# A routed expert layer behind cross attention: gate products in four column groups, routing weights made in the first expert pass, a shift moved to GpSimd, new orders of the dense steps

### What does this kernel compute?

```python
def _L0_xattn_ref(encoder_seq, decoder_seq, Wq, bq, Wk, bk, Wv, bv, ln_gamma, ln_beta):
    q = (decoder_seq @ Wq.T + bq).reshape(B, T_dec, N_HEADS, D_HEAD)
    k = (encoder_seq @ Wk.T + bk).reshape(B, T_enc, N_HEADS, D_HEAD)
    v = (encoder_seq @ Wv.T + bv).reshape(B, T_enc, N_HEADS, D_HEAD)
    kv = jnp.einsum('bthd,bthe->bhde', k, v)
    att = jnp.einsum('bqhd,bhde->bqhe', q, kv) * scale
    return layer_norm(att.reshape(B, T_dec, D_MODEL) + decoder_seq, ln_gamma, ln_beta)

def _L0_ffn_ref(tokens, gate_w, expert_w, expert_b):
    weights = jax.nn.softmax(jnp.einsum('bsh,eh->bse', tokens, gate_w), axis=-1)
    top2_w, top2_idx = jax.lax.top_k(weights, 2)
    y = jax.nn.relu(jnp.einsum('nh,edh->ned', flat, expert_w) + expert_b[None, :, :])
    sel = jnp.take_along_axis(y, flat_idx[:, :, None], axis=1)
    out = jnp.sum(sel * flat_w[:, :, None], axis=1)

x = x + _L0_xattn_ref(ctx_1024, _layernorm(x, axis=-1), ...)
x = x + _L0_ffn_ref(_layernorm(x, axis=-1), ...)
```

### Which lines change?

The gate product of a batch was four matmuls with the activations as weights and 16 moving columns (two tiles by two chunks of 128 features, accumulated by chunk). Now four matmuls take the gate weights, padded to 32 columns, as weights, each in a column group of its own, with the 128 tokens moving; their results, one for each tile and chunk, are copied by ScalarE, and a fifth matmul transposes them back and adds the chunks. The scores and the two greatest of them, with the inverse deviation, now travel in the row, which grows from 264 to 282 values; the score gaps, exps, sums and both routing weights are made in the first expert pass, for four tiles at once (two for each of the first two pairs). The shift of x1 is computed by one GpSimd instruction in place of two of ScalarE. In the dense steps TensorE, ScalarE and VectorE do their parts in another order. The rows of the second bins keep their 520 values.

```diff
-ROW = D + 8
+RSTD_COL = W0_COL
+FACTS = 8
+SCORE_COL = D + FACTS
+TOP_COL = SCORE_COL + E
+ROW = TOP_COL + 2
+ROW_PITCH = TOP_COL + 8
 FULL = D + ROW
+SUMMED = 2 * D + FACTS
...
+def weight_group(i, j):
+
+    return i * (PAIRS // 2) + j // 2
+
+
+def tiles_of_group(i, j):
+
+    return slice(2 * j - 2, 2 * j + 1, 2) if mixed_pair(i, j) else slice(2 * j - 2, 2 * j + 2)
...
+        wg_centred = sb("wg_centred", [P, KC, QUAD])
+        add_halves = sb("add_halves", [P, NT, E])
+        logits_t = sb("logits_t", [P, P])
...
+        ps_lt = ps_q[0][:, S:S + P]
...
+            quads = ident[:].rearrange("p (t c e) -> p t c e", t=NT, c=KC)
+            done(pool.tensor_tensor(add_halves[:], quads[:, :, 0, 0:E], quads[:, :, 1, 0:E], ALU.add))
...
+            def shift_of_x1(b):
+
+                pool.wait_ge(s_rstd[2], b.times(1, 1))
+                pool.tensor_tensor(rows[:, b.buf(4), :, S_COL], sigma[:], st[:, 2, b.buf(2), :, 1],
+                                   ALU.subtract).then_inc(s_shift, 1)
...
+                if p.exists():
+                    shift_of_x1(p)
...
-                    if f.c < NB - 1:
-                        pool.wait_ge(s_w0, f.times(1, 1))
-                        pool.tensor_tensor(r[:, :, W1_COL], r[:, :, W0_COL], exps[:, :, E + 1], ALU.mult).then_inc(s_w1, 1)
...
+            def gate_halves(b):
                 pe.wait_ge(s_h2t, b.times(1, 1))
-                pe.wait_ge(s_m, (b + 2).times(1, 1) if (b + 2).exists() else NB)
-                if b.c >= NB - 2:
-                    pe.wait_ge(s_sc, b.c)
-                elif b.c == 0:
+                if b.c >= 1:
+                    pe.wait_ge(s_lt, (b - 1).times(1, 1))
+                else:
                     pe.wait_ge(s_gfold, 1)
+                    pe.wait_ge(s_const, 1)
+                pe.wait_ge(s_q, (b + 2).times(2, 1) if (b + 2).exists() else 2 * NB)
                 for t in range(NT):
                     for c in range(KC):
-                        mm = pe.matmul(logits[:, t, :], h2_t[:, c, t, :], wg_centred[:, c, :],
-                                       start=(c == 0), stop=(c == KC - 1))
-                mm.then_inc(s_pg, 1)
+                        at = (t * KC + c) * QUAD
+                        mm = pe.matmul(ps_lt[at:at + QUAD, :], wg_centred[:, c, :], h2_t[:, c, t, :],
+                                       start=True, stop=True, tile_position=(0, at))
+                mm.then_inc(s_pgt, 1)
+
+            def gate(b):
+                pe.wait_ge(s_lt, b.times(1, 1))
+                pe.wait_ge(s_m, (b + 2).times(1, 1) if (b + 2).exists() else NB)
+                if b.c >= 1:
+                    pe.wait_ge(s_sc, (b - 1).times(1, 1))
+                pe.matmul(logits.rearrange("p t e -> p (t e)"), logits_t[:], add_halves[:].rearrange("p t e -> p (t e)"),
+                          start=True, stop=True).then_inc(s_pg, 1)
...
+                if s.exists():
+                    transpose_h(s)
                 if (s - 1).exists():
                     attend(s - 1)
                 if draining:
                     keep_warm(ps_kv, WARM_ATTEND if s.c == NB else WARM_GATE)
+                if (s - 3).exists():
+                    gate(s - 3)
                 if s.exists():
-                    transpose_h(s)
                     project_kv(s)
                     project_q(s, 0)
-                if (s - 3).exists():
-                    rank_tokens(s - 3)
                 if (s - 2).exists():
                     transpose_h2(s - 2)
                     if draining:
                         keep_warm(ps_kv, WARM_H2)
+                if (s - 3).exists():
+                    rank_tokens(s - 3)
                 if s.exists():
                     multiply_ktv(s)
                     project_q(s, 1)
@@ -876,7 +920,7 @@
                     sum_gate_columns(s)
                     start_ranks()
                 if (s - 2).exists():
-                    gate(s - 2)
+                    gate_halves(s - 2)
...
+                of = rstd[:, n, b.buf(2), :]
                 if n == 2:
+                    if b.c >= 4:
+                        act.wait_ge(s_row[b.buf(4)], (b - 4).uses(4, 32))
                     act.activation(sigma[:], lnv[:, n, :], ACT.Exp, scale=0.5)
-                act.activation(rstd[:, n, b.buf(2), :], lnv[:, n, :], ACT.Exp, scale=-0.5).then_inc(s_rstd[n], 1)
+                    of = rows[:, b.buf(4), :, RSTD_COL]
+                act.activation(of, lnv[:, n, :], ACT.Exp, scale=-0.5).then_inc(s_rstd[n], 1)
...
+            def copy_logit_halves(b):
+                act.wait_ge(s_pgt, b.times(1, 1))
+                if b.c >= 1:
+                    act.wait_ge(s_pg, (b - 1).times(1, 1))
+                act.activation(logits_t[:], ps_lt, ACT.Copy).then_inc(s_lt, 1)
...
+                    copy_logit_halves(f)
                 if s.exists():
                     copy_h_t(s)
                 if s.c == 0:
                     context_head(Batch(1))
-                if b.exists():
-                    shift_of_x1(b)
-                    shift_x1(b)
                 if nxt.exists():
                     inverse_root(0, nxt)
-                if f.exists():
-                    gate_exps(f)
+                if b.exists():
+                    inverse_root(2, b)
+                    shift_x1(b)
                 if p.exists():
                     inverse_root(1, p)
+                if s.exists():
+                    copy_q(s, 0)
                 if b.exists():
                     copy_h2_t(b)
-                if s.exists():
-                    copy_q(s, 0)
-                    copy_q(s, 1)
                 if nxt.exists():
                     normalise_x(nxt)
+                if s.exists():
+                    copy_q(s, 1)
...
+            def gap_exps(tiles, gapped, count):
+
+                many = len(range(tiles.start, tiles.stop, tiles.step or 1))
+                act.wait_ge(gapped[0], count)
+                act.activation(exps[:, 0:many], gaps[:, 0:many], ACT.Exp).then_inc(gapped[1], 1)
...
+                        if first_trip(i) and j == 1:
+                            act.wait_ge(s_weight0, 2 * 4)
+                        else:
+                            act.wait_ge(s_weight, 4 * weight_group(i, j))
...
+                    if k == 0 and j % 2 == 1:
+                        gap_exps(tiles_of_group(i, j), (s_gap, s_exp), weight_group(i, j))
...
@@ -1323,50 +1361,39 @@
                     centre_gate()
                 if s.c == SUM_STEP:
                     bias_less_sums()
+                if nxt.exists():
+                    dve.wait_ge(s_x[nxt.buf(4)], nxt.uses(4, 16))
+                    moments(0, nxt, x_sb[:, nxt.buf(4)])
                 if b.exists():
                     dve.wait_ge(s_x1, b.times(NT, NT))
                     moments(2, b, x1[:, b.buf(2)])
-                if f.exists():
-                    copy_scores(f)
-                if nxt.exists():
-                    dve.wait_ge(s_x[nxt.buf(4)], nxt.uses(4, 16))
-                    moments(0, nxt, x_sb[:, nxt.buf(4)])
-                if f.exists():
-                    dve.wait_ge(s_sc, f.times(1, 1))
-                    top_values(f)
-                if f.exists():
-                    dve.wait_ge(s_top, f.times(1, 1))
-                    top_indices(f)
-                    score_gaps(f)
                 if p.exists():
                     add_attention(p)
                 if f.exists():
-                    mark_experts(f)
+                    copy_scores(f)
                 if p.exists():
                     dve.wait_ge(s_att, p.times(1, 1))
                     moments(1, p, att)
+                if f.exists():
+                    top_values(f)
+                if nxt.exists():
+                    mean_shift(0, nxt)
+                if f.exists():
+                    top_indices(f)
+                    mark_experts(f)
                 if s.exists():
                     if s.c == 0:
                         dve.wait_ge(s_bkv, 16)
                     add_kv_bias(s)
-                if nxt.exists():
-                    mean_shift(0, nxt)
-                if f.exists():
-                    pick_ranks(f)
                 if p.exists():
                     scale(p)
                 if f.exists():
-                    sum_exps(f)
+                    pick_ranks(f)
+                    place(f)
                 if s.exists():
                     if s.c == 0:
                         dve.wait_ge(s_mask, 1)
                     mask_ktv(s)
-                if f.exists():
-                    invert_sums(f)
-                    place(f)
-                    first_weights(f)
-                if f.c == NB - 1:
-                    second_weights(f)
                 if p.exists():
                     finish_x1(p)
...
+            def score_gaps(tiles, gapped):
+
+                many = len(range(tiles.start, tiles.stop, tiles.step or 1))
+                best = D + TOP_COL
```

(87 more changed lines are left out.)

35 lines of the change are left out of this document (17 added, 18 removed).

### What does the profiler show before the change?

How to read it: one execution, slowest core, us unless ns; L and a number is a source line. 1 busy time by engine, 2 the same in 40 slices (tenths; PEclk the granted TensorE clock), 3 DMA queues, 4 the chain that set the end, 5 groups by cost and what they waited for, 6 DMA issues and landing times.

```text
span 825.3 us, 20749 instructions
## 1 busy us (share of the span) xinstructions
PE 743.7 (90%) x5453; PEld 653.4 (79%) x5454; DVE 671.3 (81%) x2291; ACT 586.9 (71%) x1683; POOL 579.5 (70%) x774
## 2 busy tenths in 40 slices
PE   8999999999999999999999998877886999998860
PEld 5887888888888888888886687867885799997750
DVE  5999999999999999999998788758766467665540
ACT  5988999999899999998995366545543466665530
POOL 6585777777777767766666377777777377777776
PEclk9999999999999999999999999999988999999995
DMA  7798548888878787788891699999986999999622
GB/s 236 158 253 237 158 124 229 201 201 226 245 201 238 224 260 231 228 271 266 264 290 54 193 335 325 315 313 310 318 298 232 327 403 404 405 373 320 199 103 102
DMA packets 130575, 207.76 MB, mean 252 GB/s; under 512 B 34719, under 2 KB 62879, under 8 KB 130487
## 3 DMA queue, kind: packets, MB, share of 16 engines
q1 hardware_dynamic: 101415, 123.43, 46.1%
q0 software_dynamic: 28784, 83.02, 32.8%
q10 hardware_dynamic: 288, 0.27, 0.1%
HBM read 93.14 MB, written 109.33 MB: 245 GB/s over the span
## 4 chain that ended last, share of the span: by engine, by line
PE 39%; DVE 24%; issue 13%; POOL 9%; DMA 8%; SPq 4%; ACT 3%; DVEq 0%; POOLq 0%; ACTq 0%
POOL out_rows L724 7%; PE ps_q L803 7%; DMA row_in<-bins 4%; PE ps_att L771 3%; DVE y L1290 3%; PE ps_mg L825 3%; DVE scaled L1277 3%; DVE st L1180 3%; DMA bins<-row_in,put_at 3%; DVE att L1257 2%; PE ps_mg L791 2%; DVE kv L1263 2%; PE ps_h2t L813 2%; POOL bins L724 2%; PE ps_q L924 2%
## 5 line engine op out<-in xcount | busy, mean ns | idle before, releaser
L698 POOL DMA_INDIRECT bins<-rows x128 | 129.5, 1012 | 69.9 <-POOL rows L689 47.9
L724 POOL DMA_INDIRECT bins<-row_in,put_at x135 | 131.1, 971 | 53.2 <-issue 35.5
L724 POOL DMA_INDIRECT out_rows<-y,put_at x135 | 130.9, 969 | 52.6 <-issue 36.3
L803 PE MATMUL ps_q<-h_t,wq 128*128 128x256 f32 x512 | 131.7, 379 | 1.3 <-ACT h_t L1055 1.3
L803 PEld LDWEIGHTS ps_q<-h_t,wq 128*128 128x128 f32 x512 | 91.8, 189 | 14.8 <-ACT h_t L1055 1.7
L1180 DVE BATCH_NORM_STATS2 st<-y 128x6 f32<-128x512 f32 x128 | 89.6, 701 | 5.2 <-DMA y<-in_x 3.1
L924 PE MATMUL ps_q<-we_head,row_head 128*128 x288 | 87.8, 305 | 3.8 <-DVE row_rest L1470 3.6
L585 POOL TENSOR_TENSOR c_rest<-c_sb,c_head 128x240 fp32r<-128x240 f32 x64 | 47.8, 748 | 58.2 <-DVE y L1290 56.0
L673 POOL TENSOR_TENSOR y<-y,beta_sb 128x512 f32<-128x512 f32 x64 | 85.2, 1332 | 0.8 <-DVE y L1290 0.8
L1125 ACT ACTIVATE ps_q<-ps_q,row_in 128x256 f32<-128x256 f32 x128 | 52.0, 444 | 42.0 <-PE ps_q L926 42.0
L926 PE MATMUL ps_q<-we,row_head 128*128 x288 | 81.5, 283 | 0.0
(11 more groups left out here) (216 smaller groups left out, 2326.6 us busy)
## 6 DMA issues: line engine op xcount, KB each, us to landing
bins<-zeros SPq DMA_DIRECT2D x35, 1024.0 KB, 5.4
row_in<-bins SPq DMA_DIRECT2D x136, 260.0 KB, 2.7
row_in<-bins SPq DMA_DIRECT2D x134, 132.0 KB
y<-in_x SPq DMA_DIRECT2D x64, 256.0 KB
c_sb<-in_ctx_t SPq DMA_DIRECT2D x64, 120.0 KB, 2.8
we<-in_we_t SPq DMA_DIRECT2D x8, 512.0 KB, 5.5
we<-be_dram POOLq DMA_DIRECT2D x8, 512.0 KB, 7.1
we<-row_in POOLq DMA_DIRECT2D x8, 512.0 KB, 5.7
```

The costliest lines, as they stand in the source:

```text
L698: pool.indirect_dma_start(out=bins[0], in_=r[:, t, :], out_offset=bass.IndirectOffsetOnAxis(ap=r[:, t, POS_COL:POS_COL + 1].bitcast(I32), ...
L724: pool.indirect_dma_start(out=bins[1] if k == 0 else out, in_=row_in[:, t, :] if k == 0 else y[:, t, :], out_offset=bass.IndirectOffsetOnA ...
L803: mm = pe.matmul(ps_q[dc][:, 0:S], wq[:, c, dc * P:(dc + 1) * P], h_t[:, c, :, :], start=(c == 0), stop=(c == KC - 1))
```

### How long did it take before?

| what | value |
|---|---|
| time, median of 3 runs | 828.24 us (827.19 to 831.0) |
| profiled execution, time and span | 827.02 us, span 825.3 us |
| PE busy | 743.7 us, 90% of the span |
| PEld busy | 653.4 us, 79% |
| DVE busy | 671.3 us, 81% |
| ACT busy | 586.9 us, 71% |
| POOL busy | 579.5 us, 70% |
| DMA | 207.76 MB, mean 252 GB/s |
| mean granted TensorE clock | 0.973 |

### What happened to the run time?

The edit cost 1.1% of the run time.

The changed kernel takes 837.02 us (median of 6 runs, 832.24 to 841.27) against 827.31 us (6 runs, 827.03 to 831.0). The ratio is 1.0107, with a 95% interval of 1.0069 to 1.0144: it is slower by about 1%. The profiled execution took 836.25 us, span 834.5 us.

The account below looks back on a forecast made before the run. TensorE was taken to set the dense part's pace, with VectorE nearly as full. From 828 us, less 23 in the dense part, plus 8 in the first pass, came 813; predicted 814 us, between 798 and 836, faster 0.72.

Parts of the forecast that it names:

- 23 us gained in the dense part: Dense part: the shorter gate takes 0.37 us from each of about 62 steps, 23 us in all.
- 8 us lost in the first expert pass: First expert pass: some 4 us for its opening stretch, perhaps 4 us for longer rows and the wait on weights.
- Four small VectorE operations and an exp cost about 0.8 us a group, and most of it falls into idle time.: First expert pass: weight work costs about 0.8 us for every two pairs; after the opening, VectorE's idle time takes most.
- The opening of the pass stretches by some 4 us.: First pass, 470 to 500 us: VectorE is busy 27.23 of 30 us, so added weight work lengthens it some 4 us.
- The longer rows and the wait of the weighting add perhaps 4 us.: First expert pass: longer rows, at DMA share 0.88 to 0.98, and each weighting's wait on its weights add perhaps 4 us.
- The four column groups run side by side, and the gate falls from 0.97 to 0.6 us.: Dense step, TensorE: gate is about one full product, one more adding halves, and small weight loads, 0.6 us by estimate.
- rival of 853 us: Dense part: column groups run one after another, gate 1.25 us instead of 0.97, adding 17 us; slower had chance 0.19.
- other form, near 838 us: Dense part: column groups overlap by half, but the chain through GpSimd and the copies stalls the step; slower 0.19.
- stall by GpSimd and the copies: Dense step: the chain through GpSimd and the copies stalls it, part of the case near 838 us; slower 0.19.
- That takes 0.37 us from each step.: Dense part: the gate's fall from 0.97 to 0.6 us shortens each of about 62 steps by 0.37 us.
- VectorE is nearly as full as TensorE, so its step must shrink too.: Dense part, 150 to 350 us: VectorE busy 196.57 us, so a shorter TensorE step counts only if VectorE's shrinks too.

### Why was the prediction wrong?

It forecast 814 us, faster by 14, from 23 us gained in the dense part and 8 us lost in the first expert pass. The kernel became 1.1% slower (827.31 to 837.02 us), outside the range.

Two terms of the sum were mis-sized, and together they make the 23 us between forecast and result. The dense part gave 7.3 us instead of 23, which is 15.7 us too little. The first pass cost 16.5 us instead of 8, which is 8.5 us too much.

**The main cause of the slow-down is a hand-over in the first expert pass.** The sum had only a part of 4 us for it, put down without a row. The routing weights are made there by VectorE from exps of ScalarE, and ScalarE must have them before it can weigh the next pair. VectorE makes them behind its sums of the pair before, and its next sums wait for ScalarE's weighing, so the two engines take turns: a group of two pairs took 5.17 us in the trace, and ScalarE waited 51.5 us of 150 for the weights. With only the two blocks exchanged in VectorE's order, weights first and sums after, the kernel took 825.75 us instead of 837.02, 0.4 us less than its own kernel before instead of 9.7 us more. With all weight work kept and the weighting not waiting for it, it took 824.53 us; with no weight work in the pass, 822.26 us. So of the 14.8 us between the changed kernel and the one without weight work, 10 to 12.5 us are the wait, and 2 to 5 us the instructions. The traces divide it a little otherwise: the pass grew by 6.3 us with the instructions (182.7 to 189.0 us) and by another 9.9 us with the wait (to 198.9 us).

**Step by step.**

- "Four small VectorE operations and an exp cost about 0.8 us a group, and most of it falls into idle time." This held in the main. They are five, 0.95 us by their means, with 0.26 us for the exp. The pass before the change ran in quick stretches of 7.61 us for four pairs between waits for row transfers, 9.69 us on average. The added instructions raise the shortest time to 9.4 us, still below that average, so most of them hide. The wait raises it to 9.99 us, above the average, and then nothing hides: the average becomes 10.43 us. That gives (10.43 - 9.69) x 17 = 12.6 us for 68 pairs, and the start of the pass adds 2.7 us (11.7 us instead of 9.0 from the first transpose to the first start from which four pairs are counted).
- "The opening of the pass stretches by some 4 us." It stretched by 8.2 us, from 24.2 to 32.4 us between the first transpose and a point some 12 pairs later. With the weights made first it was still 30.9 us, 6.6 us more than before, while the rest of that pass took no longer than before (129.0 against 130.1 us for the next 52 pairs). So what the instructions cost, they cost in the opening.
- "The longer rows and the wait of the weighting add perhaps 4 us." Mis-sized, and this is the step that turned the sign. The rows of 282 values cost nothing in the pass (182.7 us without weight work, 182.4 before the change); the wait costs 10 to 12.5 us. No row stands behind its price. It could have been read off the order of the instructions: the weights come behind 0.87 us of sums, which they do not need.
- "The four column groups run side by side, and the gate falls from 0.97 to 0.6 us." This held, and was better than that: 0.36 us for the four and 0.15 us for the product that adds the halves, 0.51 us. The Trainium skill, "TensorE: Matmul & The Clock Gate", Part 3, says that matmuls in distinct column groups run concurrently, with 2.38 times for three of 512 moving columns; the trace agrees in kind, eight records of 285 ns each (two for each product) within 0.43 us. The rival of 853 us, one group after another, did not occur. Its other form, near 838 us, comes close to the measured time by luck: it wanted the groups to overlap by half only, and they cost less than forecast. Its stall by GpSimd and the copies came in part (6.0 us, below).
- "That takes 0.37 us from each step." It took 0.25 us: undisturbed steps went from 6.64 to 6.39 us. The other TensorE work of the step grew by 0.21 us (6.39 - 0.51 = 5.88 us, against 6.64 - 0.97 = 5.67). The projection ahead of the column groups holds TensorE 0.95 us instead of 0.86, but the other projection, with no column group beside it, also went to 0.91 us. Which part of this belongs to the column groups and which to the new order was not tried. The page "TensorEngine Tiling (Array Packing)" of the Trainium skill, under Key Properties, says that changing the tiling mode drains TensorE; a longer stay of the neighbours agrees with it, and does not prove it.
- "23 us over the dense part." Only 7.3 us arrived. The lower floor (the length of an undisturbed step) is worth 0.25 x 63 = 15.8 us. Against it, the time above the floor rose by 6.0 us, from 7.6 us (425.9 us for 63 steps less 63 x 6.64) to 13.6 us (416.2 less 63 x 6.39), and the way from the last batch's attention sum to the first transpose of the pass by 2.4 us, from 21.2 to 23.6 us. The gate has one more hop there (TensorE, ScalarE, TensorE), which may be the reason; no run separates it.
- "VectorE is nearly as full as TensorE, so its step must shrink too." This was wrong. With gaps, sums, reciprocal and first weight back in VectorE's dense step, the undisturbed step was 6.42 us instead of 6.39, and the kernel took 825.53 us. So carrying this work into the pass bought 0.03 us in such a step. In the mean step it bought 0.08 us (6.69 against 6.61), some 5 us in all, of which about half could be the spread between traces of equal dense steps (6.59 to 6.66 us). Once the pass has to make the weights, nothing is left of it.

What made the time above the floor is open in part. The waits of 150 to 350 us of the changed kernel name GpSimd, both for the shift of x1 (rows) and for the low part of the context, which the projection needs (c_rest):

```profile
ACT rows L1070 <- POOL rows L692: 16.6, 31, 1.9
...
PEld ps_kv L788 <- POOL c_rest L606: 5.9, 11, 1.6
```

Before, TensorE's weight loads waited 1.0 us for those context rests. The timeline shows what stands ahead of such waits, an issue of a transfer of expert weights by GpSimd:

```profile
254.99 1.34 POOL L687 DMA_DIRECT2D we<-row_in  x1
255.80 1.26 POOL L606 TENSOR_TENSOR c_rest<-c_sb,c_head 128x240 fp32r<-128x240 f32 x1
...
257.11 0.49 PE L788 MATMUL ps_kv<-row_head,c_head 128*120 128x512 f32 x1 [0.26 <-POOL c_rest L606]
...
257.86 0.59 POOL L692 TENSOR_TENSOR rows<-sigma,st 128x2 f32<-128x2 f32 x1
...
258.49 0.91 ACT L1070 ACTIVATE rows<-y,rows 128x256 f32<-128x256 f32 x2 [0.71 <-POOL rows L692]
```

GpSimd issues 16 of these transfers in the dense part. In the changed kernel the 15 steps that follow them (two fall together) are all long, and hold 7.6 of the 13.6 us above the floor; before, 15 steps with such an issue held 5.1 of 7.6 us. So about 2.5 of the 6.0 us lie there. Nearly all the rest lies in the first 80 us, which hold 5.6 us above the floor where they held 2.2, and stays open. With the shift given back to ScalarE the kernel took 836.49 us, no better, and ScalarE was then busy 193.92 of 200 us. GpSimd as the cause is read from the trace, not shown by a run.

Taken together: with the weights handed over early, or made in the dense steps, the kernel takes 825.5 to 825.8 us, a ratio of 0.9996 and 0.9987 with intervals that hold 1. The rest of the change is worth about nothing in either form; with the rows short again as well it is worth 0.4% (823.31 us, 0.9961). The loss came from the hand-over, and the missing gain from the dense part.

### What carries over to other kernels?

When work moves into a loop that two engines share, price the hand-over, not only the instructions: write down, in program order, what stands between the last input and the first consumer, and put the new result ahead of whatever its inputs do not need. Compare the new shortest time of an iteration with the mean that the transfers allow (here a rise from 7.61 to 9.4 us, under a mean of 9.69, mostly hides; 9.99 does not). A busy share of 97 or 98% does not say that an engine sets the pace: putting four instructions of 0.15 to 0.18 us back on VectorE, which was busy 193.94 of 200 us, cost 0.03 us in an undisturbed step.

### What did the runs show of the hardware?

- Four fp32 products of 128 moving columns, each with 32 weight columns in a column group of its own, took 0.36 us from start to start, weight loads included. Each product and each load has two records; the eight matmul records are 285 ns each and the eight loads took 0.16 us together. They share all 128 rows of the array, and their loads still ran while products of the other groups were under way:

```profile
187.27 0.16 PEld L858 LDWEIGHTS ps_q<-h_t,wg_centred 128*32 128x32 f32 x8 [0.33 <-issue]
```

- VectorE's records overlap in the dense step: instructions of 0.15 to 0.18 us were followed by the next start after 0.07 to 0.12 us. The length of a record is more than the room that it takes.
- GpSimd's records of small operations on 128x2 elements are 0.19 us long in quiet steps and 0.57 to 0.59 us in a step behind an issue of an expert weight transfer, and its sum of 128x512 elements 1.27 and 1.85 us. In that step (255.80 to 258.72 us) all five records are longer by 0.4 to 0.6 us, while the first two start 0.66 us apart, as in a quiet step. That looks like one delay carried from record to record, and not like five slower operations; no run tried it.
